# Edge sort with groups of 32 records and carried partial groups, in place of groups of 8

**Profiler page.** One profiled execution on the slowest core, in us unless ns is written; L12 is line 12 of the kernel. 1 busy time (PEld: TensorE's weight loads), 2 busy tenths in 40 slices (PEclk: granted clock), 3 DMA queues, 4 the chain that ended last, 5 costly groups with the idle time before them and its releaser, 6 DMA issues.

```text
span 1359.4 us, 20254 instructions
## 1 busy us (share of the span) xinstructions
PE 1055.6 (78%) x5500; PEld 849.9 (63%) x5501; DVE 748.6 (55%) x1665; ACT 593.2 (44%) x1534; POOL 682.2 (50%) x658
## 2 busy tenths in 40 slices
PE   2499867984666676777767655829999999999996
PEld 1277634543455564656555443628999999899995
DVE  9988554553565666666666638863333333333330
ACT  0144323445755655656565526313333333333332
POOL 4558756666566666666666664022333333333332
PEclk9699978997778888887778776759999999999998
DMA  6022133223222222323222234882121222212121
GB/s 153 7 64 57 31 89 90 89 91 91 82 88 87 86 82 86 91 85 92 86 86 90 90 93 155 310 274 53 32 39 32 35 36 32 39 32 39 32 36 20
DMA packets 57517, 108.12 MB, mean 80 GB/s; under 512 B 16718, under 2 KB 39155, under 8 KB 55395
## 3 DMA queue, kind: packets, MB, share of 16 engines
q0 software_dynamic: 33792, 73.32, 21.2%
q1 hardware_dynamic: 23260, 33.36, 7.8%
q10 hardware_dynamic: 390, 0.60, 0.2%
HBM read 88.83 MB, written 18.40 MB: 79 GB/s over the span
## 4 chain that ended last, share of the span: by engine, by line
PE 56%; DVE 16%; issue 13%; another core or an unknown queue 7%; ACT 3%; DVEq 3%; DMA 1%; POOL 0%; ACTq 0%; SPq 0%; POOLq 0%
PE ps L743 15%; PE ps L754 15%; PE ps L613 10%; DVE arena_c L1195 5%; PE ps L660 4%; PE ps L591 4%; PE ps L576 3%; ACT arena_e L835 2%; PE ps L622 2%; DVEq L1183 1%; PE ps L733 1%; PE ps L752 1%; DVEq L1181 1%; DVE small L1333 1%
## 5 line engine op out<-in xcount | busy, mean ns | idle before, releaser
L510 POOL DMA_INDIRECT arena_c<-y_d,arena_e x440 | 425.5, 967 | 245.1 <-issue 106.5
L613 PE MATMUL ps<-arena_c,arena_e 128*125 128x256 f32 x880 | 289.4, 462 | 198.4 <-DVE arena_c L1195 153.0
L613 PEld LDWEIGHTS ps<-arena_c,arena_e 128*125 128x125 f32 x880 | 184.3, 227 | 283.5 <-issue 257.5
L1195 DVE TENSOR_TENSOR arena_c<-arena_c,ps 125x256 f32 x440 | 183.0, 416 | 208.0 <-remote 93.9
L835 ACT ACTIVATE arena_e<-arena_e 128x125 f32<-128x125 bf16 x440 | 204.0, 508 | 136.1 <-PE ps L613 82.9
L536 POOL DMA_INDIRECT out<-arena_a,bn x56 | 91.4, 1633 | 280.0 <-ACT arena_a L970 276.9
L754 PE MATMUL ps<-arena_c,arena_d 128*128 x896 | 208.4, 386 | 0.0
L959 ACT ACTIVATE arena_d<-ps,small 128x128 f32<-128x128 f32 x448 | 121.9, 383 | 184.8 <-PE ps L743 184.8
L754 PEld LDWEIGHTS ps<-arena_c,arena_d 128*128 128x128 f32 x896 | 165.6, 190 | 27.0
L1474 DVE TENSOR_SCALAR arena_a<-ps,small 128x128 f32<-128x128 f32 x112 | 40.8, 406 | 171.2 <-PE ps L733 171.2
L743 PEld LDWEIGHTS ps<-arena_a,arena_d 128*128 128x128 f32 x896 | 106.7, 195 | 2.6 <-DVE arena_a L1474 1.2
(11 more groups left out here) (318 smaller groups left out, 1322.1 us busy)
## 6 DMA issues: line engine op xcount, KB each, us to landing
arena_c<-in_W SPq DMA_DIRECT2D x8, 1024.0 KB
arena_a<-in_W SPq DMA_DIRECT2D x8, 1024.0 KB, 12.6
arena_c<-y_d,arena_e POOLq DMA_INDIRECT x440
x<-in_x SPq DMA_DIRECT2D x5, 560.0 KB
z_d<-x SPq DMA_DIRECT2D x5, 560.0 KB
out<-x SPq DMA_DIRECT2D x5, 560.0 KB
y_d<-arena_c SPq DMA_DIRECT2D x15, 125.0 KB
y_d<-arena_a SPq DMA_DIRECT2D x10, 125.0 KB
```

The source lines that it names most:

```text
L510: pool.indirect_dma_start(ring[:, b % GR, :], None, io["y_d"], bass.IndirectOffsetOnAxis(gix[:, b:b + 1], 0)).then_inc(gth[b % GR], 16)
L613: nc.tensor.matmul(pair(b), sel[b % SR], ring[:, b % GR, :], start=True, stop=True).then_inc(g_mm, 1)
L1195: V.tensor_tensor(part, part, pair(b), ALU.add).then_inc(g_acc, 1)
```

**Starting point.**

- median of 3 runs: 1363.04 us (1362.78 to 1368.46)
- profiled execution: 1361.23 us, its span 1359.4 us
- busy in the span: PE 78%, DVE 55%, POOL 50%, ACT 44%
- granted TensorE clock, mean: 0.869

**Computes.**

```python
xn = _layernorm(x, axis=-1)                     # x: 3125 nodes x 256
# _L0_gnn_ref(xn, src, dst, edge_weight, W, b): 50000 edges
gathered = edge_val[:, None] * x[edge_col]      # edge_col = dst
support = jax.ops.segment_sum(gathered, edge_row, num_segments=N)  # edge_row = src
gnn = jax.nn.relu(jnp.concatenate([x, support], axis=1) @ W + b)
# the layer: a linear-attention branch (mix) beside it, then a top-2 mixture of 8 experts
x = x + gnn + mix(xn)
x = x + ffn(_layernorm(x, axis=-1))
```

**Patch.** Groups have 32 record slots instead of 8. A tile's edges of one chunk that don't fill a group aren't written out as a padded group: a matmul with `keep_on` takes the last, partial group of each tile from the staged chunk, ScalarE copies it to `carry`, and a matmul with `place_hot` adds it at that tile's first place in the next chunk. So one chunk has at most 128 groups and goes out in one scatter of 128 rows instead of three, 20 in place of 60. EB, the number of 128-record blocks and so of gathers, is 415 in place of 440. The width of the moving side of a sort matmul is NF * NQ = 192 in place of 144. The read-back is split over two queues, the gathers start when the first two transposed fields are ready, and the bias is added to the sums in two halves. The node tiles that run ahead of the chunks are 10 in place of 6, three of them ahead of the sum of the slot numbers, and the layer norm's values are made before the groups' numbers.

```diff
--- before.py
+++ after.py
-GE = 8
-GCOL = 3
-NQ = GCOL * GE
+GE = 32
+NQ = GE
 NF = 6
 EG = 128 // GE
-KG = (KC * T + NT * (GE - 1)) // GE
-assert NK * KC == EC and KG <= GCOL * 128
-EB = (NK * KG + NT * (EG - 1)) // EG
-BQ = 112
+KG = (KC * T + 2 * NT * (GE - 1)) // GE
+assert NK * KC == EC and KG <= 128
+EB = (EC * T + NT * 127) // 128
+BQ = 104
 assert EB <= 4 * BQ
...
-AHEAD = 6
-KL = KG - (GCOL - 1) * 128 + 2
+AHEAD = 10
+EARLY = 3
...
-            sp.wait_ge(e_scat, 16 * NK * GCOL)
-            sp.dma_start(recs_raw.rearrange("p q e f -> p q (e f)"),
-                         io["rec_d"][0:SPARE, :].rearrange("(q p g) n -> p q (g n)", q=4, p=BQ)).then_inc(recs_in, 16)
+            sp.wait_ge(e_scat, 16 * NK)
+            sp.dma_start(recs_raw.rearrange("p q e f -> p q (e f)")[:, 0:2, :],
+                         io["rec_d"][0:SPARE, :].rearrange("(q p g) n -> p q (g n)", q=4, p=BQ)[:, 0:2, :]).then_inc(recs_in, 16)
...
+            chain(P.tensor_tensor(spare, spare, places, ALU.subtract))
+            pool.wait_ge(e_part, 1)
+            chain(P.tensor_tensor(over_[:, 0:NK - 1], over_[:, 0:NK - 1], dumped[:, 0:NK - 1], ALU.add))
...
+            for k in range(1, NK):
+                P.tensor_scalar(place_hot[:, k, :], iota[0:NT, :], gfirst_t[:, k:k + 1], None, ALU.is_equal).then_inc(e_place, 1)
 
             pool.wait_ge(e_dest, 1)
             pool.wait_ge(filled, 16)
             for k in range(NK):
                 pool.wait_ge(e_stage, k + 1)
-                for g in range(GCOL):
-                    m = 128 if g + 1 < GCOL else KL
-                    pool.indirect_dma_start(io["rec_d"], bass.IndirectOffsetOnAxis(didx[0:m, GCOL * k + g:GCOL * k + g + 1], 0),
-                                            stage[0:m, k, g, :], None).then_inc(e_scat, 16)
+                pool.indirect_dma_start(io["rec_d"], bass.IndirectOffsetOnAxis(didx[:, k:k + 1], 0), stage[:, k, :], None).then_inc(e_scat, 16)
...
             pool.wait_ge(gix_ready, 1)
             for b in range(EB):
                 need(pool, g_mm, b - GR + 1)
+                if b == GR - 1:
+                    pool.wait_ge(e_tr, 2)
                 pool.indirect_dma_start(ring[:, b % GR, :], None, io["y_d"],
...
             turn(0)
-            for t in range(AHEAD):
+            for t in range(EARLY):
+                tile(t)
+            for u in range(5):
+                pe.wait_ge(e_prod, u + 1)
+                for t in range(5 * u, 5 * u + 5):
+                    mm = nc.tensor.matmul(ps[0:T, 3, 0:EC], ident_h[0:T, 0:T], prod[:, t, :, :].rearrange("p c k -> p (c k)"),
+                                          start=False, stop=(t == NT - 1))
+            mm.then_inc(e_slot, 1)
+            for t in range(EARLY, AHEAD):
                 tile(t)
             for k in range(NK):
                 pe.wait_ge(e_hot, k + 1)
                 need(pe, e_stage, k - 1)
                 for c in range(KC):
-                    mm = nc.tensor.matmul(ps[:, k % 2, 0:NF * NQ], hotp[k % 2][:, :, c], hotf[k % 2][:, c // 4, :, c % 4],
-                                          start=(c == 0), stop=(c == KC - 1))
+                    mm = nc.tensor.matmul(ps[:, k % 2, 0:NF * NQ], hotp[k % 2][:, c // 4, :, c % 4], hotf[k % 2][:, c // 4, :, c % 4],
+                                          start=(c == 0), stop=(k == 0 and c == KC - 1))
+                    if k >= 1 and c == KC // 2:
+                        if k == 1:
+                            pe.wait_ge(e_part, 1)
+                            pe.wait_ge(e_read, 1)
+                        pe.wait_ge(e_stage, k)
+                        nc.tensor.matmul(ps[0:NT, 3, 0:NF * NQ], keep_on[:, k - 1, :], stage[:, k - 1, :], start=True, stop=True).then_inc(e_left, 1)
+                if k >= 1:
+                    pe.wait_ge(e_place, k)
+                    pe.wait_ge(e_carry, k)
+                    mm = nc.tensor.matmul(ps[:, k % 2, 0:NF * NQ], place_hot[:, k, :],
+                                          carry[(k - 1) % 2], start=False, stop=True)
                 mm.then_inc(e_mm, 1)
                 if AHEAD + k < NT:
                     tile(AHEAD + k)
 
             pe.wait_ge(e_stage, NK)
-            pe.wait_ge(recs_in, 16)
+            pe.wait_ge(recs_in, 32)
             psb = psf[:, 0:NF * 256].bitcast(BF16).rearrange("p (f n) -> p f n", f=NF)
             for f in range(NF):
                 for q in range(4):
                     mm = nc.tensor.transpose(psb[:, f, 128 * q:128 * q + BQ], recs_raw[:, q, :, f], ident_b[0:BQ, 0:BQ])
+                if f == 1:
+                    mm.then_inc(e_tr, 1)
             mm.then_inc(e_tr, 1)
             pe.wait_ge(e_rec, 3)
...
             def stage_out(k):
                 act.wait_ge(e_mm, k + 1)
-                nc.scalar.activation(stage[:, k, :, :].rearrange("p g (e f) -> p f (g e)", f=NF),
+                nc.scalar.activation(stage[:, k, :].rearrange("p (e f) -> p f e", f=NF),
                                      ps[:, k % 2, 0:NF * NQ].rearrange("p (f q) -> p f q", f=NF), ACT.Copy).then_inc(e_stage, 1)
...
+            def carry_out(k):
+                act.wait_ge(e_left, k + 1)
+                nc.scalar.activation(carry[k % 2].rearrange("p (f e) -> p f e", f=NF),
+                                     ps[0:NT, 3, 0:NF * NQ].rearrange("p (e f) -> p f e", f=NF), ACT.Copy).then_inc(e_carry, 1)
+
             for k in range(NK):
                 stage_out(k)
                 if AHEAD + k < NT:
                     tile(AHEAD + k)
-
+                if k + 1 < NK:
+                    carry_out(k)
+
+            act.wait_ge(e_scat, 16 * NK)
+            act.dma_start(recs_raw.rearrange("p q e f -> p q (e f)")[:, 2:4, :],
+                          io["rec_d"][0:SPARE, :].rearrange("(q p g) n -> p q (g n)", q=4, p=BQ)[:, 2:4, :]).then_inc(recs_in, 16)
...
+            below, before_ = in_tile, delta
+            V.tensor_scalar(ng, gcum2, 1.0 / GE, up(GE), ALU.mult, ALU.add)
+            chain(V.tensor_scalar(below, before_, 1.0 / GE, down(GE), ALU.mult, ALU.add))
+            V.tensor_scalar(ng, ng, ROUND, -ROUND, ALU.add, ALU.add)
+            chain(V.tensor_scalar(below, below, ROUND, -ROUND, ALU.add, ALU.add))
+            chain(V.tensor_tensor(koff.rearrange("p (k t) -> p t k", k=NK), ng.rearrange(tk, t=NT), below.rearrange(tk, t=NT), ALU.subtract))
+            chain(V.tensor_tensor_scan(gcum, in_chunk, koff, 0.0, ALU.mult, ALU.add))
+            chain(V.tensor_tensor(gfirst, gcum, koff, ALU.subtract))
+            chain(V.tensor_tensor(gcum2.rearrange(tk, t=NT), gfirst.rearrange("p (k t) -> p t k", k=NK), below.rearrange(tk, t=NT), ALU.subtract))
+            chain(V.scalar_tensor_tensor(koff[0:T, :], gcum2[0:T, :], float(GE), before_[0:T, :], ALU.mult, ALU.add))
+            chain(V.scalar_tensor_tensor(ebase, ps[0:T, 1, 0:NT * NK], -MID, koff[0:T, :], ALU.add, ALU.add))
+            v.sem_inc(e_groups, 1)
+            for u in range(5):
+                V.tensor_tensor(prod[:, 5 * u:5 * u + 5, :, :], member[:, 5 * u:5 * u + 5, :, :],
+                                ebase.rearrange(tk, t=NT)[:, 5 * u:5 * u + 5, :].unsqueeze(2).to_broadcast([T, 5, KC, NK]),
+                                ALU.mult).then_inc(e_prod, 1)
+
...
+            chain(V.tensor_tensor(ng_t[:, :, 0:NK - 1], ng_t[:, :, 0:NK - 1], below_t[:, :, 1:NK], ALU.subtract))
+            last_k = below[:, 0:(NK - 1) * NT].rearrange("p (k t) -> p k t", t=NT)
+            chain(V.tensor_tensor(last_k, gcum_k[:, 0:NK - 1, :], ng.rearrange("p (t k) -> p k t", t=NT)[:, 0:NK - 1, :], ALU.mult))
+            chain(V.tensor_scalar(keep_on, last_k, -1.0, pcol, ALU.add, ALU.is_equal))
+            V.tensor_reduce(dumped[:, 0:NK - 1], keep_on, AX, ALU.add)
+            own = in_chunk[0:NT, :].rearrange("p (k t) -> p k t", k=NK)
+            chain(V.tensor_tensor(own, gfirst_k[0:NT, :, :], ident[0:NT, 0:NT].unsqueeze(1).to_broadcast([NT, NK, NT]), ALU.mult))
+            chain(V.tensor_reduce(gfirst_t, own, AX, ALU.add))
+            v.sem_inc(e_part, 1)
...
                 chain(V.tensor_scalar(pa.rearrange("p (k c) -> p k c", k=NK)[:, lo:hi, :],
                                       ps[0:T, 3, 0:EC].rearrange("p (c k) -> p k c", c=KC)[:, lo:hi, :], MID, None, ALU.add))
                 chain(V.tensor_scalar(pb[:, cols], pa[:, cols], 1.0 / GE, down(GE), ALU.mult, ALU.add))
-                chain(V.tensor_scalar(pb[:, cols], pb[:, cols], ROUND, -ROUND, ALU.add, ALU.add))
-                chain(V.tensor_scalar(pc[:, cols], pb[:, cols], 1.0 / 128, down(128), ALU.mult, ALU.add))
-                chain(V.tensor_scalar(pc[:, cols], pc[:, cols], ROUND, -ROUND, ALU.add, ALU.add))
-                V.scalar_tensor_tensor(e_p[:, cols], pc[:, cols], -128.0, pb[:, cols], ALU.mult, ALU.add)
-                chain(V.scalar_tensor_tensor(pa[:, cols], pb[:, cols], -float(GE), pa[:, cols], ALU.mult, ALU.add))
```

(95 more changed lines are left out.)

31 lines of the change are left out of this document (13 added, 18 removed).

**Forecast.** The prediction took the gathers' stretch to be set mostly by the rate of gathers. From 1363 us it took 31 for fewer gathers and added 9 for a later first gather: 1341 us, between 1324 and 1357.

**Effect.** The edit saved 2.4% of the run time.

The changed kernel takes 1331.24 us (median of 9 runs, 1328.27 to 1337.1); the kernel before took 1364.24 us beside it (10 runs, 1359.4 to 1370.45). The ratio is 0.9759, with a 95% interval of 0.9735 to 0.9783: 33 us or 2.4% faster. The profiled execution took 1330.63 us, its span is 1328.8 us.

The account below looks back on a forecast made before the run.

Parts of the forecast that it names:

- 25 gathers x 1.50 us, of which I count five sixths, 31 us: Gathers' stretch: 25 fewer gathers at 1.50 us give 37 us; five sixths, 31 us, counted because interleaved attention work stays.
- The rest is the queue's own pace: Gathers' stretch: of GpSimd's waits, 82.0 us are for free ring slots; the remainder was read as the queue's pace.
- The first gather about 9 us later: Sort before the gathers: chunks 16 us longer, end 5 us shorter, early work gaining 2 us; first gather at some 190 us.
- The chunks were forecast 16 us longer: Sort's 20 chunks: wider matmuls and products plus about half a microsecond of carry, some 0.8 us a chunk.
- TensorE's matmuls grow less than in proportion: Sort matmuls on TensorE: widening from 144 to 192 lengthens them by less than the width grows.
- The start was forecast 2 us earlier: Ahead of the sort's first chunk: moving work there gains perhaps 2 us.
- The end of the sort: Last chunk's matmuls to first gather, 16.9 us before: one scatter, split read-back and earlier start take 5 us off.
- growth of VectorE's products: Sort chunk on VectorE: five products grow from 0.455 to about 0.6 us each, about 0.8 us more a chunk.
- attention segments bound by their own chain, blocks mere filling: Gathers' stretch: 25 gathers give only a few microseconds, sort chunks lose 1 us each; about 1374 us; slower given 0.08.

**Why the prediction was right, and where its reasons were not.**

The measured time, 1331.24 us, lies within the predicted 1324 to 1357 us and 10 us under the predicted 1341.

**The main cause: 25 blocks fewer.** A block is one gather of 128 rows, one selection matrix, one matmul of two passes and one add. With the changed kernel brought back to 440 blocks, and nothing else undone, the time rose from 0.9759 to 1.0062 of the kernel before; with the old kernel cut to 415 blocks it fell to 0.9693. Against the changed kernel's 0.9759 and the old kernel's 1 that is 41 and 42 us for 25 blocks, 1.65 us for one. The rest of the change, the new sort with its early node tiles and its read-back, costs 8.5 us (the 1.0062 at equal block counts). 8.5 - 41 gives the measured -33 us.

**"25 gathers x 1.50 us, of which I count five sixths, 31 us": right in kind, too small.** The discount was for attention work that stays when blocks go. None was due: the stretch from the first gather to the last lost 40.1 us, more than 25 times its mean step of 1.50. This is the term that was off, by 9 to 11 us, and it explains the 10 us between forecast and result.

**"The rest is the queue's own pace": not borne out.** The step read GpSimd's 0.946 us and its unexplained waits as the pace of the gather's side. The profile of the kernel before already had a sign against it. It follows the chain of work that ended last back from the last instruction, at each step to what released it; in this chain TensorE (PE) has 56%, VectorE (DVE) 16%, and GpSimd (POOL) less than 1%, though 20% is put down to no engine:

```profile
PE 56%; DVE 16%; issue 13%; another core or an unknown queue 7%; ACT 3%; DVEq 3%; DMA 1%; POOL 0%; ACTq 0%; SPq 0%; POOLq 0%
```

With gathers of 32 rows in place of 128, GpSimd's part of a gather was 0.862 us, the DMA traffic a quarter, and the stretch 626 us in place of 618; the 35 us that GpSimd was spared came back as 32 us more of waiting for free ring slots. Nor did the relief of any other engine give a block's price back. VectorE freed of 73 us of reciprocals: 611 us; this and the small gathers at once: 616 us; both in one execution each, and not clear of what two executions of one kernel differ by. ScalarE freed of 85 us of selections: 624 us, ratio 0.9756. TensorE's block matmuls cut to a quarter of their columns, which made them 78 us shorter over 480 us: 623 us, ratio 0.9720. VectorE freed of reading and unpacking tile numbers into registers, some 112 us in its queue by an estimate from the medians: 21 us gained by the ratio, 0.9605, the most of all.

The four engines run the blocks and the attention in one fixed order each, bound by a ring of 15 gather slots, one of 8 selections and two pairs of sums in PSUM. When one was relieved, another took its place: with narrow matmuls TensorE's wait for the adds grew from 128 to 197 us, and in the chain that ended last TensorE's block matmuls fell from 19.0% to 9.9% while VectorE's adds, reciprocals and register work grew from 18.2% to 26.2%. That this hand-over is what sets 1.65 us is argued from those shifts and not shown. No run changed the depth of a ring or the order, and none took away the 1.25 us that GpSimd needs from gather to gather when it waits for nothing, or TensorE's weight loads. This stays open.

**"The first gather about 9 us later": the number came right by luck.** It came 8.1 us later, and two terms of the sum were off by 12 to 13 us each, in opposite directions. (The four node tiles that moved ahead of the chunks are counted on neither side here, as in the forecast.)

- The chunks were forecast 16 us longer, 0.8 us each: half a microsecond for the carry and the rest for wider matmuls. With a node tile beside it, a chunk (timed by ScalarE's copies of two chunks one after the other) went from 4.64 to 6.02 us, 1.4 us more. The carry is 0.62 us of it, by the run without the carry. The wider matmuls are nearly all of the rest, 0.76 us in 20 of them: "TensorE's matmuls grow less than in proportion" was right (1.28 for a width of 1.33), but some 0.3 us was put down for it. The 20 chunks took 20.6 us more although four node tiles of 1.93 us had left them, so 28 us more for their own work.
- The start was forecast 2 us earlier. It came 7.1 us earlier although these four node tiles now stand ahead of it, so 15 us of TensorE's work were won. The layer norm's values are made first, and the first node tile starts at 38.7 us in place of 58.4, while VectorE still computes places. That this order is the reason is read from the diff and the starts; no run took it back alone.
- The end of the sort, with one scatter in place of three left to issue and a split read-back, took 5.4 us less, where 5 were forecast.

The forecast's growth of VectorE's products was near (0.455 to 0.552 us, where 0.6 was forecast), but VectorE waits for TensorE in most of the chunks (19.7 us in all), so it didn't set their pace.

**The rival, "attention segments bound by their own chain, blocks mere filling", about 1374 us:** it would have made 440 blocks as fast as 415. They are 41 us slower.

**What to carry to other kernels.**

When a stage is a long interleaving of the same unit over four engines, price the unit by adding or removing whole units, not by the busy time of one engine. The busy shares here (TensorE 70%, VectorE 64%, GpSimd 64%, ScalarE 62% of 480 us) named no culprit, and VectorE's doesn't count its register work; one run with 25 units more gave the price, 1.65 us, and six runs that each relieved one or two parts gave back at most 21 us. Read the chain that ended last before an engine is taken for the limit: here GpSimd's share of it was under 1%.

A forecast whose total fits may hide terms that cancel: take the same start and end of a group on both sides, and compare each term. A sort that costs 8 us more may well be paid for by padding that it saves downstream.

**What the runs showed of the hardware.**

- A gather of 32 rows takes GpSimd 0.862 us, one of 128 rows 0.946 us: most of the cost of an indirect DMA on GpSimd doesn't depend on the rows.
- The sort's matmuls read their moving side at every fourth bf16 element. Start to start they take 135 ns for 144 columns (before) and 173 ns for 192 (changed), at a granted clock of 1.00, so 0.94 and 0.90 ns a column. The 25 matmuls that sum the slot numbers read 400 fp16 columns side by side and take 5.17 us in all, some 0.5 ns a column. The carry's two matmuls read 192 bf16 columns side by side and take 252 and 255 ns (median), where a sort matmul of 192 takes 352. The Trainium skill, page SBUF — State Buffer, section Door 1: The DMA port swizzle, says that SBUF has lines of 16 bytes and gives full bandwidth with two hits to a line, so that a stride of up to 8 bf16 elements is free. A stride of 4 is well within that, and these rows differ from it; since the kinds of matmul differ in more than the stride (their weights have other sizes and lie otherwise), no run isolates it.
- The sort's weight loads fell from 146 to 116 ns when their elements lay 8 bytes apart instead of 40.
- With the block's matmuls cut to a quarter of their columns, TensorE was busy 282 of 480 us in place of 336, and its granted clock in this stretch was 0.70 of full speed in place of 0.81, both means between the levels of 1.2 and 2.4 GHz. The 200 matmuls of the attention's output, unchanged by the edit, took 635 ns on average in place of 573.
- Reading a packed tile number into VectorE's registers and unpacking it takes time in its queue that its busy time doesn't show: 303 ns for a load and 190 ns for the operation behind it, 45 ns for each arithmetic step on a register (medians, changed kernel).
